# Transformer layer on one core: the order of scores and projection of v on TensorE, and of score additions on VectorE

## The edit

On TensorE the next batch's `qk` now stands in front of `project_v`. On VectorE all four score additions come in a row at the start of a step, then `add_bv` (it was in the second half of the step before, ahead of the additions), then the first maximum, the reciprocal of the last group, the mask, the second maximum, and only then `add_residual` and the two last maxima. A new field `evac` tells where `add_bv` is due. VectorE's step is cut in two functions, and its hardware loop now begins with a step's `second_half` and ends with the next step's `first_half`; the loops of the other engines stay as they were.

```diff
@@
+    value = lambda p: 0 if p == pairs - 1 else 2 if pair(p + 1) and p != pairs - 2 else None
-                value=0 if p == pairs - 1 else 2 if pair(p + 1) and p != pairs - 2 else None,
+                value=value(p), evac=value(p if b else p - 1) == 2,
@@ on VectorE
-            def step(p, u, b, on):
+            def first_half(p, u, b, on):
...
                 else:
                     if on.attn:
-                        scores(t, p, b, 0)
-                        scores(t, p, b, 1)
-                    if on.done:
-                        add_residual(t - 2, p - 1, (u - 1) % UNROLL, b)
+                        for g in range(G):
+                            scores(t, p, b, g)
+                    if on.evac:
+                        add_bv(t + 1, (u + b) % 2, 1 - b)
+                    if on.attn:
+                        highest(t, b, 0)
+                    if on.prev:
+                        invert(t - 1, 1 - b, G - 1)
                     if on.mask:
                         negate_mask(p + b, 1 - b)
                     if on.attn:
-                        scores(t, p, b, 2)
-                        highest(t, b, 0)
-                    if on.prev:
-                        invert(t - 1, 1 - b, G - 1)
+                        highest(t, b, 1)
+                    if on.done:
+                        add_residual(t - 2, p - 1, (u - 1) % UNROLL, b)
                     if on.attn:
-                        scores(t, p, b, 3)
-                        for g in range(1, G):
+                        for g in range(2, G):
                             highest(t, b, g)
...
+            def second_half(p, u, b, on):
+                t = p * 2 + b
                 if on.prev:
                     context(t - 1)
...
-                if on.value == 2:
-                    add_bv(t + 2, (u + 1) % 2, b)
...
-            run(dve, step)
+            def run_halves():
+
+                first, last = 4, PAIRS - 5
+                for p in range(-2, first):
+                    for b in range(2):
+                        first_half(p, p % UNROLL, b, half(p, b, PAIRS))
+                        second_half(p, p % UNROLL, b, half(p, b, PAIRS))
+                first_half(first, first % UNROLL, 0, steady(0))
+                with dve.Fori(0, (last - first + 1) // UNROLL) as i:
+                    for m in range(2 * UNROLL):
+                        u, b = divmod(m, 2)
+                        second_half(i * UNROLL + (first + u), (first + u) % UNROLL, b, steady(b))
+                        u, b = divmod(m + 1, 2)
+                        first_half(i * UNROLL + (first + u), (first + u) % UNROLL, b, steady(b))
+                for p in range(last + 1, PAIRS + 1):
+                    for b in range(2):
+                        if p > last + 1 or b:
+                            first_half(p, p % UNROLL, b, half(p, b, PAIRS))
+                        second_half(p, p % UNROLL, b, half(p, b, PAIRS))
+
+            run_halves()
@@ on TensorE
                     norm.transpose(pe, p + 2, (u + 2) % UNROLL, b)
-                if on.begin == -2:
-                    pe.wait_ge(norm.w_low["v"], 1)
-                if on.value == 2:
-                    at_least(pe, copied, q * G + 3)
-                    project_v(t + 2, x, b)
...
                 if on.mask:
                     qk(t + 1, u + b, 1 - b)
+                if on.begin == -2:
+                    pe.wait_ge(norm.w_low["v"], 1)
+                if on.value == 2:
+                    at_least(pe, copied, q * G + 3)
+                    project_v(t + 2, x, b)
```

More of the change, by code:

```diff
@@ L514, in _ @@
             low(dve, 2, range(CH // 2))
-Half = namedtuple("Half", "attn prev done mask bias proj value turn gains stats load norm tail last split_o first_o begin end")
+Half = namedtuple("Half", "attn prev done mask bias proj value evac turn gains stats load norm tail last split_o first_o begin end")
 def half(p, b, pairs):
@@ L530, in steady @@
 def steady(b):
-    return Half(attn=True, prev=True, done=True, mask=True, bias=True, proj=True, value=2, turn=True, gains=True, stats=b == 0, load=b == 0,
+    return Half(attn=True, prev=True, done=True, mask=True, bias=True, proj=True, value=2, evac=True, turn=True, gains=True, stats=b == 0, load=b == 0,
                 norm=True, tail=False, last=False, split_o=False, first_o=False, begin=None, end=None)
```

## What the kernel has to compute

```python
emb = silu(sin_emb(timestep)) @ W_ada + b_ada
scale, shift = split(emb[:, None, :], 2, axis=-1)
x = ln(src) * (1.0 + scale) + shift
q, k, v = (heads(x @ W + b) for W, b in ((Wq, bq), (Wk, bk), (Wv, bv)))      # (64, 16, 128, 32)
scores = einsum('bhqd,bhkd->bhqk', q / sqrt(32), k) + attention_bias          # (64, 16, 128, 128)
probs = softmax(where(src_mask, -inf, scores), axis=-1)
x = x + (merge(einsum('bhqk,bhkd->bhqd', probs, v)) @ Wo + bo)
h = ln(x) * g2 + beta2
return x + gelu2(h @ W1 + b1) @ W2 + b2                                       # W1 512x2048, W2 2048x512
```

## Where the time went without the edit

| | |
|---|---|
| median of 3 runs | 2480.98 us (2473.13 to 2484.55) |
| profiled execution: time / span | 2483.05 us / 2481.2 us |
| busy in the whole span: TensorE, VectorE, ScalarE, GpSimd | 95%, 72%, 53%, 74% |
| attention, 500 to 800 us: busy of TensorE, VectorE, ScalarE, GpSimd | 291.12, 239.54, 192.28, 221.50 us of 300 |
| granted TensorE clock in that stretch | 1.00 |
| last batches and change to feed-forward, 1100 to 1200 us: TensorE busy | 79.06 of 100 us |
| feed-forward, 1200 to 2481 us: TensorE busy | 1255.57 of 1281 us |

### Profiler output for the unedited kernel

How to read it: one execution, slowest core, us unless ns; L and a number is a source line. 1 busy time by engine, 2 the same in 40 slices (tenths; PEclk the granted TensorE clock), 3 DMA queues, 4 the chain that set the end, 5 groups by cost and what they waited for, 6 DMA issues and landing times.

```text
span 2481.2 us, 61264 instructions
## 1 busy us (share of the span) xinstructions
PE 2363.0 (95%) x21010; PEld 2219.3 (89%) x21010; DVE 1787.4 (72%) x2921; ACT 1326.2 (53%) x3663; POOL 1824.2 (74%) x1785
## 2 busy tenths in 40 slices
PE   4999999999999999987999999999989999999998
PEld 2888888888888888877999999999979999999998
DVE  4787777778887877777666666666577776766776
ACT  2666666666666666575555555555543333333332
POOL 3777777777777777678777777777897767677675
PEclk8999999999999999999999999999999999999999
DMA  7434443444434443433343434343465565556563
GB/s 240 123 121 132 138 137 118 127 134 139 131 121 134 139 130 121 117 91 128 135 161 141 153 144 161 144 157 144 151 216 171 186 191 183 179 186 191 169 195 125
DMA packets 288978, 372.26 MB, mean 150 GB/s; under 512 B 28544, under 2 KB 202752, under 8 KB 288768
## 3 DMA queue, kind: packets, MB, share of 16 engines
q1 hardware_dynamic: 288768, 369.57, 45.7%
HBM read 251.81 MB, written 117.70 MB: 149 GB/s over the span
## 4 chain that ended last, share of the span: by engine, by line
PE 55%; POOL 22%; issue 16%; DVE 4%; DMA 1%; ACT 1%; POOLq 0%; SPq 0%; DVEq 0%; ACTq 0%
PE up L1544 14%; PE up L1542 13%; PE up L1543 13%; POOL bias L656 9%; POOL s L596 4%; POOL xres L127 3%; POOL xres L129 3%; PE turn L1542 2%; PE turn L1544 2%; PE turn L1543 2%; PE turn L245 1%; POOL raw L163 1%; PE turn L899 1%; PE psD L899 1%; PE turn L901 1%
## 5 line engine op out<-in xcount | busy, mean ns | idle before, releaser
L1542 PE MATMUL up<-T,wc 128*128 128x256 f32 x1792 | 511.2, 285 | 15.9 <-DVE gu L1416 8.4
L1544 PE MATMUL up<-T,wc 128*128 128x256 f32 x1792 | 507.9, 283 | 0.0
L1543 PE MATMUL up<-T,wc 128*128 128x256 f32 x1792 | 505.3, 282 | 0.0
L596 POOL TENSOR_TENSOR s<-s,rinv 128x512 f32<-128x512 f32 x254 | 264.5, 1042 | 260.5 <-DVE rinv L790 260.0
L712 ACT ACTIVATE s<-s,nmx 128x128 f32<-128x128 f32 x1024 | 396.2, 391 | 29.6 <-DVE nmx L784 24.1
L1542 PE MATMUL up<-wc,gs 128*128 128x256 f32 x1280 | 360.3, 281 | 2.2 <-DVE gs L1499 2.2
L1543 PE MATMUL up<-wc,gs 128*128 128x256 f32 x1280 | 359.9, 281 | 0.0
L1544 PE MATMUL up<-wc,gs 128*128 128x256 f32 x1280 | 359.8, 281 | 0.0
L1542 PEld LDWEIGHTS up<-T,wc 128*128 128x128 f32 x1792 | 339.3, 189 | 19.9 <-DVE gu L1416 9.6
L656 POOL TENSOR_TENSOR bias<-bias,mneg 128x512 f32<-128x512 f32 x256 | 336.4, 1336 | 11.1 <-DVE mneg L795 11.1
L1543 PEld LDWEIGHTS up<-T,wc 128*128 128x128 f32 x1792 | 340.7, 190 | 0.0
(11 more groups left out here) (209 smaller groups left out, 7002.0 us busy)
## 6 DMA issues: line engine op xcount, KB each, us to landing
bias<-in_bias SPq DMA_DIRECT2D x128, 512.0 KB, 5.4
gated<-gu SPq DMA_DIRECT2D x128, 512.0 KB, 2.6
adab<-ada_rows SPq DMA_DIRECT2D x64, 512.0 KB, 5.3
gbuf<-gated SPq DMA_DIRECT2D x64, 512.0 KB, 3.9
gu<-gated SPq DMA_DIRECT2D x63, 512.0 KB, 3.8
xin<-in_x SPq DMA_DIRECT2D x32, 512.0 KB, 4.9
resid<-rout SPq DMA_DIRECT2D x64, 256.0 KB, 2.0
r<-resid SPq DMA_DIRECT2D x16, 1024.0 KB, 6.0
```

The lines of the kernel that those rows point to most:

```text
L596: eng.tensor_tensor(s[:, b, heads, :], s[:, b, heads, :], rinv[:, b, heads].unsqueeze(2).to_broadcast([P, HG, S]), ALU.mult).then_inc(done, 1)
L1542: pe.matmul(out_ap, sh, mh, start=start, stop=False)
L1543: pe.matmul(out_ap, sh, ml, start=False, stop=False)
L1544: return pe.matmul(out_ap, sl, mh, start=False, stop=stop)
```

## Expected

TensorE was taken to bound the attention's batches, so only its stalls could be won: 2481 - 30 = 2451 us, taken as 2454 because some waits would come back; range 2438 to 2478 us.

## On the chip

The kernel needs nearly the same time, 0.31% less.

The changed kernel took 2472.3 us (median of 16 runs, 2463.6 to 2476.6) against 2480.9 us before: a ratio of 0.9969, with a 95% interval of 0.9958 to 0.9979. It is faster by 0.2 to 0.4%, or 8.5 us, where 27 us (1.1%) were forecast. The profiled execution has a span of 2471.1 us; before it was 2481.2 us.

What follows compares the result with a forecast made beforehand.

Steps and rivals of the forecast that it cites:

- TensorE is the limit, and its stalls at the transposes are what can be won: Attention's 64 batches: TensorE busy 291.1 of 300 us; transposes of P wait 9.5 us for VectorE, 7.4 us for GpSimd.
- The work without waits takes 15.8 us a batch; the gain is 30 us: TensorE's attention batches, 16.6 and 16.1 us before: both transpose waits go, about 0.5 us a batch, 30 us over 60.
- The evacuation of v behind four additions fits, with some 0.8 us of slack: VectorE's evacuation of v waits behind 2.5 us of additions; projections give about 5.6 us; less slack after the statistics half.
- The slower rival: VectorE evacuates v late after each statistics half; TensorE stands 1.5 us or more per pair: 2499 us; slower had chance 0.09.
- The pause at VectorE's loop's end "only moves, I count nothing for it": VectorE's pause at its loop's end, 2.8 us each time, moves into a half without slack; counted as nothing.

## Looking back

### Why the prediction was wrong

**The outcome.** 2454 us were forecast and 2472.3 us measured. The new order would have shortened the batches by 32 us in all, but the changed place of VectorE's hardware loop made five loop ends cost 18.8 us of TensorE's time, where they had cost 2.1 us. With the loop begun one step later the kernel took 2450.2 us, and with that loop written out 2451.3 us.

**TensorE is the limit, and its stalls at the transposes are what can be won: right.** From 200 to 860 us TensorE was idle for 20.2 us before, and for 0.2 us in the new order without VectorE's loop.

**The work without waits takes 15.8 us a batch; the gain is 30 us: right.** Batches away from the loop ends take 15.84 us, before it was 15.88 to 16.82, 16.39 on average. Over the 45 of them that is 24.6 us, and over the ten at the loop ends it would be 7.6 us more: 32.2 us, of which 2.1 us are what the old loop ends had cost and 30.1 us the order's own.

**The evacuation of v behind four additions fits, with some 0.8 us of slack: right.** In an ordinary batch of the changed kernel VectorE's evacuation ended at 618.95 and TensorE began to write its bank at 620.07, without a wait; 1.1 us lay between. After a half with statistics it was 634.65 and 635.91, 1.3 us, where less slack than elsewhere had been forecast. The slower rival (VectorE late after each statistics half, 1.5 us or more a pair) did not happen away from the loop ends. The same slack is gone where anything else is put in: with the old order on TensorE, which leaves 2.9 us less between the scores and the next projection, all 18 batches of a stretch waited for this evacuation.

**The pause at VectorE's loop's end "only moves, I count nothing for it": this step failed.** The pause had been read from the waits ("2.8 us each time"; that is the longest, two took 5.2 us), and that it would move into a half without slack was said too, yet it was priced at zero. In place of zero it cost 16.7 us more than before. Before the change it stood ahead of the score additions, where VectorE otherwise has to wait for the scores and, two additions on, for the output projection. The kernel before, at a loop's end and then at the same place of an ordinary step:

```profile
589.82 1.29 DVE L779 TENSOR_TENSOR s<-psS,bias 128x512 f32<-128x512 f32 x2 [2.49 <-issue]
591.02 0.68 DVE L805 TENSOR_TENSOR rout<-psD,xres 128x512 f32<-128x512 f32 x1
...
621.02 1.29 DVE L779 TENSOR_TENSOR s<-psS,bias 128x512 f32<-128x512 f32 x2 [0.56 <-PE psS L914]
623.88 0.69 DVE L805 TENSOR_TENSOR rout<-psD,xres 128x512 f32<-128x512 f32 x1 [1.58 <-PE psD L901]
```

The pause of 2.49 us stands in place of waits of 2.14 us. So it was mostly covered: a loop's end cost TensorE 0.3 to 0.6 us. The change put it behind the statistics, where VectorE comes just in time for the context. There it cost 3.5 to 3.6 us in four turns and 4.5 us in one, by three stalls of TensorE: for the context's low part, for v, for the residual. In the old order the new place alone made the kernel slower, 2492.8 against 2482.3 us, and its five loop ends cost 15.0 us against 2.1. With the new order and the old place the kernel took 2460.2 us, and the loop ends cost 13.7 us against 18.8. So the new place is worth 12.9 us in the old order, but only 5.1 us in the new one, which has taken the cover away at the old place too (v's evacuation, 1.1 us of slack, stands right behind it). The rest of the 12 us between 2472.3 and 2460.2 lies mostly outside of the loop ends, in last batches and a feed-forward part that the place does not touch. Against a loop end in the odd step, where VectorE waits 2.2 to 2.9 us for `pv` anyway, it is 18.9 us by the spans and 22 us by the medians.

**The pause also got longer, which the sum did not foresee.** It was 2.4 to 2.8 us before and 4.1 to 5.1 us after. In the pauses of before the DMA engines were about 5% busy, after the change 45 to 60%, as loads run there. That this made them longer is not shown: the longest, 5.07 us, had the least share, and with the new order at the old place, with 5 to 7%, they took 3.1 to 3.5 us. Two such stretches, the kernel before (length, busy times of PE, PEld, DVE, ACT and POOL, clock, DMA share, GB/s):

```profile
587.30:589.80 2.50, 2.50 (x22) 1.97 (x18) 0.03 (x1) 1.40 (x8) 2.31 (x3) 1.00 0.05 13
```

and the changed one:

```profile
593.90:598.10 4.20, 4.18 (x46) 3.16 (x44) 0.16 (x1) 3.67 (x17) 0.00 (x0) 1.00 0.57 218
```

**The start was left out: 3.6 us.** The first `pv` began at 93.2 us, before at 89.6. In the first steps v's evacuation stands behind four additions and behind the splitting of Wo (2.3 us), and TensorE waits for it for 3.4 and 1.8 us; before it had waited 2.0 us for ScalarE and 0.4 us for v:

```profile
72.02 0.58 PE L923 MATMUL turn<-xT_hi,wk_hi 128*128 128x256 f32 x1 [3.44 <-DVE v L772]
...
85.61 0.38 PE L923 MATMUL turn<-xT_hi,wq_hi 128*128 128x256 f32 x1 [1.82 <-DVE v L772]
```

The granted clock has a part in it: from 70 to 80 us it was 0.83 after the change, some of the time at the lower of its two levels (1.2 GHz), and 1.00 before. The wait of 3.4 us stands right ahead of that: the matmul behind it took 0.58 us, the like one behind the wait of 1.8 us 0.38 us. With the loop begun one step later, which changes nothing up to here, the same two waits took 3.45 and 1.82 us, the clock was 0.66 from 70 to 80 us, and the first `pv` began at 95.6 us.

**The account.** Spans: -32.2 (all 55 batches at 15.84 us) + 18.8 (loop ends) + 3.6 (start) + 0.5 (last batches) - 0.9 (feed-forward part) = -10.2 us; measured -10.1 us, and -8.5 us between the medians.

**Both parts of the order are needed.** VectorE's order alone, without a loop on that engine, took 2483.9 us, TensorE's alone 2507.1 us (both on a chip where the kernel before took 2475.6 us), both together, without that loop, 2451.3 us (before on that chip: 2482.3 us). With VectorE's alone the evacuation of v comes too late for the next projection; with TensorE's alone VectorE waits longer for v ahead of its first two additions and then still for the output projection ahead of the last two.

### What to carry to other kernels

A hardware loop's end can stop its engine for several microseconds (2.4 to 5.1 here): look in the trace for a wait of an engine that nothing releases, once in each turn, and put it where that engine waits for others anyway, or write the loop out if the engine has few instructions. When a change removes the slack of an engine, price every pause of it anew at its new place. And a reordering on one engine can be worth nothing, or cost 1%, until the engine that feeds on it is reordered too.

### What the runs showed of the hardware

The pause at VectorE's loop's end is 2.4 to 2.8 us in the kernel before, 3.1 to 3.5 us with the new order and the loop at its old place (DMA share 5 to 7%), 2.9 to 3.4 us with the old order and the new place (26 to 33%), 4.1 to 5.1 us after the change (45 to 60%) and, in four of five, 3.9 to 5.1 us with the loop one step later (about 100%). The longest ones go with busy DMA engines, but the share does not order them alone, and no run changed it by itself. The Trainium skill says in "Runtime: NRT & Kernel Launch", section "Instruction fetch mechanics", that a taken branch to a place outside the window of instructions at hand forces a fetch by DMA before the engine goes on. The runs agree with it so far as the pause vanished with the loop, and as the only packets around the quiet pause of the kernel before (587.0 to 590.0 us) were three of instructions:

```profile
q14 instruction: 2, 0.02, 2.1%
q8 instruction: 1, 0.02, 2.0%
```

Over the whole kernel q14 moved 92 packets in every run that kept VectorE's loop and 102 in both that had it written out, while q8 kept its 118; so q14 would be VectorE's queue. That VectorE waited for its two packets is not shown, as the profile gives no releaser for the pause.

In the kernel before, from 500 to 800 us, VectorE's `rout<-rout,bo_bc` (two inputs in SBUF) took 0.69 us with GpSimd quiet and up to 1.55 us beside GpSimd's `xres<-xres,adab`, while `rout<-psD,xres`, which has one input in PSUM, took 0.68 or 0.69 us in every batch. The Trainium skill has this as a rule in "SBUF — State Buffer", section "Who interferes with whom": a VectorE instruction with two SBUF inputs contends with a GpSimd instruction that reads SBUF; the trace agrees.
